# The softmax sums of the seventh head pair inverted straight out of PSUM, in an eight-core attention kernel

### What does this kernel compute?

```python
xn = layernorm(x)                                    # x: (4, 1024, 128)
k, q, v = (einsum('ihd,bpd->biph', W, xn) for W in (W_K, W_Q, W_V))     # 16 heads of 64
scores = einsum('biph,biqh->biqp', k, q)
attn = softmax((tril(scores) - 1e10 * (1 - mask)) / sqrt(64), axis=-1)  # causal
z = einsum('biph,biqp->biqh', v, attn)
s = einsum('df,bqf->bqd', W_O, z.transpose(0, 2, 1, 3).reshape(4, 1024, -1))
g = silu(relu(xn @ W1 + b1) @ W2 + b2)               # W1: 128x512, W2: 512x128
out = x + s * g
```

### What does the change do?

For pair 6 (PAIRS - 2) the product with ones takes 64 columns of ones over all 512 queries of each head, so that each sum stands on the 64 partitions of its head. DVE inverts the bank in two halves (RS) into a new tile `recip_next`, and GpSimd's Z.6 reads that. C.6, RA.6, RR.6, RB.6 and RC.6 are gone. GpSimd rounds the weights of chunks 2 and 3 (WH), which ScalarE did, and takes their low parts (WS), which DVE did. All five lists are new; of them the diff below shows some first and last lines.

```diff
 ORDER = {
     "pe": [
-        "D.0 X.0 D.1 D.2 D.3 D.4 X.1 KH K.0.0 Q.0 W1.1 B.0.0 B.0.1 W1.3 K.1.1 K.0.1 W1.0 V.0.2 B.0.2 B.0.3 K.2.0 W1.2",
...
-        "B.6.5 K.7.1 Q.7 K.7.0 V.1.2 V.1.7 L.3 L.4 B.7.0 S.5.1 S.5.2 S.5.3 S.5.4 S.5.5 B.7.1 PV.4.0 PV.4.1 PV.4.2",
-        "B.7.2 S.6.0 S.6.1 S.6.2 B.7.3 PV.4.3 PV.4.4 PV.4.5 B.7.4 S.6.3 S.6.4 B.7.5 S.6.5 PV.5.0 PV.5.1 PV.5.2 PV.5.3",
-        "PV.5.4 PV.5.5 S.7.0 S.7.1 S.7.2 PV.6.0 PV.6.1 PV.6.2 PV.6.3 PV.6.4 PV.6.5 L.5 L.6 S.7.3 S.7.4 S.7.5 PV.7.0",
-        "PV.7.1 PV.7.2 PV.7.3 PV.7.4 PV.7.5 LL.0 LL.1 O.0 O.1 O.2 O.3 O.4 O.5 O.6 LO.0 LO.1",
+        "D.0 D.1 D.2 D.3 X.0 X.1 D.4 KH K.0.0 Q.0 K.0.1 W1.0 W1.3 B.0.0 B.0.1 Q.1 W1.2 K.1.1 W1.1 B.0.2 V.0.3 B.0.3",
...
+        "PV.4.2 B.7.2 S.6.0 S.6.1 S.6.2 B.7.3 PV.4.3 PV.4.4 PV.4.5 B.7.4 S.6.3 S.6.4 B.7.5 S.6.5 PV.5.0 PV.5.1 PV.5.2",
+        "PV.5.3 PV.5.4 PV.5.5 L.5 S.7.0 S.7.1 S.7.2 S.7.3 S.7.4 S.7.5 O.0 O.1 O.2 O.3 L.6 PV.6.0 PV.6.1 PV.6.2 PV.6.3",
+        "PV.6.4 PV.6.5 LL.0 LL.1 PV.7.0 PV.7.1 PV.7.2 PV.7.3 PV.7.4 PV.7.5 O.4 O.5 O.6 LO.0 LO.1",
     ],
     "act": [
-        "DV.0 NN.0 DV.1 X.0 NN.1 W1S X.1 WS.0 K.0.0 Q.0 W1.1 WS.1 W1.3 K.1.1 K.0.1 W1.0 V.0.2 WS.2 K.2.0 W1.2 V.0.0",
...
-        "C.3 E.3 C.4 S.5.1 S.5.2 S.5.3 S.5.4 S.5.5 T.6 S.6.0 S.6.1 S.6.2 E.4 S.6.3 S.6.4 S.6.5 T.7 E.5 S.7.0 S.7.1",
-        "S.7.2 C.5 E.6 C.6 S.7.3 S.7.4 S.7.5",
+        "DV.0 DV.1 NN.0 NN.1 X.0 X.1 W1S K.0.0 WS.0 Q.0 K.0.1 W1.0 W1.3 WS.1 Q.1 W1.2 K.1.1 W1.1 V.0.3 EX K.2.1 K.1.0",
...
+        "S.5.3 S.5.4 C.3 C.4 E.3 S.5.5 T.6 S.6.0 S.6.1 S.6.2 S.6.3 E.4 S.6.4 S.6.5 T.7 C.5 S.7.0 S.7.1 S.7.2 S.7.3",
+        "E.5 S.7.4 S.7.5 E.6",
     ],
     "dve": [
-        "MO.0 MO.1 VA.0 NA.0 NB.0 MO.2 MO.3 VA.1 NA.1 NB.1 X.0 X.1 K.0.0 Q.0 B.0.0 B.0.1 K.1.1 W1S K.0.1 B.0.2 B.0.3",
...
-        "B.7.4 M.6.1 RR.4 M.6.2 B.7.5 M.6.3 M.6.4 T.7 M.6.5 M.7.0 M.7.1 M.7.2 M.7.3 RR.5 RR.6 M.7.4 M.7.5 G LL.0 LZ.0",
-        "LL.1 LZ.1 LP LO.0 LO.1",
+        "MO.0 MO.1 MO.2 VA.0 MO.3 NA.0 VA.1 NB.0 NA.1 NB.1 X.0 X.1 W1S K.0.0 Q.0 K.0.1 B.0.0 B.0.1 Q.1 K.1.1 B.0.2",
...
+        "M.4.5 M.5.0 B.6.3 B.6.4 B.6.5 M.5.1 T.6 M.5.2 B.7.0 M.5.3 B.7.1 M.5.4 M.5.5 B.7.2 B.7.3 RR.3 M.6.0 B.7.4",
+        "M.6.1 B.7.5 T.7 M.6.2 RR.4 M.6.3 M.6.4 M.6.5 G M.7.0 M.7.1 M.7.2 M.7.3 RR.5 M.7.4 RS.0 RS.1 M.7.5 LL.0 LL.1",
+        "LZ.0 LZ.1 LP LO.0 LO.1",
     ],
     "pool": [
-        "NP.0 FH FL NP.1 W1S WS.0 WS.1 A.0.1 A.0.2 A.0.3 A.0.4 A.0.5 A.1.1 A.1.2 A.1.3 A.1.4 A.1.5 A.2.1 A.2.2 A.2.3",
-        "A.2.4 A.2.5 A.3.1 A.3.2 A.3.3 A.3.4 A.3.5 Z.0 A.4.1 A.4.2 A.4.3 A.4.4 A.4.5 Z.1 A.5.1 A.5.2 A.5.3 A.5.4 Z.2",
-        "A.5.5 A.6.1 A.6.2 Z.3 A.6.3 A.6.4 A.6.5 Z.4 A.7.1 A.7.2 A.7.3 Z.5 Z.6",
+        "NP.0 NP.1 FH FL W1S WS.0 WS.1 WH.2 WS.2 A.0.1 A.0.2 A.0.3 A.0.4 A.0.5 A.1.1 WH.3 A.1.2 A.1.3 WS.3 A.1.4",
+        "A.1.5 A.2.1 A.2.2 A.2.3 A.2.4 A.2.5 A.3.1 A.3.2 A.3.3 A.3.4 A.3.5 A.4.1 A.4.2 Z.0 A.4.3 Z.1 A.4.4 A.4.5",
+        "A.5.1 A.5.2 A.5.3 A.5.4 A.5.5 Z.2 A.6.1 A.6.2 A.6.3 A.6.4 Z.3 A.6.5 A.7.1 A.7.2 A.7.3 Z.4 Z.5 Z.6",
     ],
     "sp": [
-        "RA.0 RB.0 RA.1 RC.0 RB.1 RA.2 RC.1 RA.3 RB.2 RB.3 RC.2 RA.4 RC.3 RB.4 RC.4 RA.5 RA.6 RB.5 RC.5 RB.6 RC.6",
+        "RA.0 RB.0 RA.1 RC.0 RB.1 RA.2 RC.1 RB.2 RC.2 RA.3 RA.4 RB.3 RC.3 RB.4 RA.5 RC.4 RB.5 RC.5",
     ],
 }
...
             if e[0] == "B":
                 return max_free, piece_no[e] + 1
             if e[0] == "L":
-                return sums_free, e[1] + 1
+                return (sums_free, e[1] + 1) if e[1] < PAIRS - 2 else (next_recip, 2)
             return free_of(e), halves_before[e] + 1
 
         ffn_through = (proj_full, use[("W2",)] + 1)
...
                     t = (2 * e[1] + 2) * EACH - 1
                     nc.gpsimd.tensor_scalar(x_nat[:, t, :], x_nat[:, t, :], rstd[:, t:t + 1], shift[:, t:t + 1],
                                             ALU.mult, ALU.add).then_inc(xn_pool, 1)
+                if e[0] == "WH":
+                    pool.wait_ge(w_in[e[1]], 16)
+                    nc.gpsimd.tensor_copy(w_hi[:, e[1]], w_raw[:, e[1]]).then_inc(w_hi_done[e[1]], 1)
                 if e[0] == "WS":
                     split_w(e[1])
                 if e[0] == "A":
...
                 if e[0] == "Z":
 
                     p = e[1]
-                    pool.wait_ge(r_in[p % 2], 32 * (p // 2 + 1))
+                    if p == PAIRS - 2:
+                        pool.wait_ge(next_recip, 2)
+                    else:
+                        pool.wait_ge(r_in[p % 2], 32 * (p // 2 + 1))
                     pool.wait_ge(z_out, p + 1)
-                    nc.gpsimd.tensor_tensor(z[:, p, :], z[:, p, :], recip_wide[p % 2], ALU.mult).then_inc(z_done, 1)
+                    by = recip_next[:, :] if p == PAIRS - 2 else recip_wide[p % 2]
+                    nc.gpsimd.tensor_tensor(z[:, p, :], z[:, p, :], by, ALU.mult).then_inc(z_done, 1)
 
         @block.tensor
         def _(pe):
...
                     p = e[1]
                     claim(e)
                     pe.wait_ge(summing, (p + 1) * SUMS)
-                    for k in range(4):
-                        last = mm(bank_of(e)[k * 32:(k + 1) * 32, 0:HALF], ones[:, 0:32],
-                                  acc[p % 2][:, k // 2, (k % 2) * (OWN // 2):(k % 2 + 1) * (OWN // 2)],
-                                  start=True, stop=True)
+                    if p == PAIRS - 2:
+                        for h in (0, 1):
+                            last = mm(bank_of(e)[lo_half(h), :], ones[:, :], acc[p % 2][:, h, :],
+                                      start=True, stop=True)
+                    else:
+                        for k in range(4):
+                            last = mm(bank_of(e)[k * 32:(k + 1) * 32, 0:HALF], ones[:, 0:32],
+                                      acc[p % 2][:, k // 2, (k % 2) * (OWN // 2):(k % 2 + 1) * (OWN // 2)],
+                                      start=True, stop=True)
                     last.then_inc(sums_full, 1)
                 if e[0] == "O":
 
...
                         last = mm(end[:, 0, :], wo_sb[:, p, :], z[:, p, :], start=(p == 0), stop=(p == LAST - 2))
                     else:
                         pe.wait_ge(exp_done, PAIRS * NS)
-                        pe.wait_ge(sums_free, LAST)
+                        pe.wait_ge(sums_free, LAST - 1)
+                        pe.wait_ge(next_recip, 2)
                         for i in (0, 1):
                             mm(finish[:, i, 0:WIDE[i]], wo_sb[:, p, :], z[:, p, ENDS[i]],
                                start=True, stop=False)
...
 
                     i = e[1]
                     pe.wait_ge(summing, LAST * SUMS + SUMS_AFTER[ADDED - 1])
-                    pe.wait_ge(sums_free, LAST)
+                    pe.wait_ge(sums_free, LAST - 1)
+                    pe.wait_ge(next_recip, 2)
                     pe.wait_ge(max_free, PAIRS * NB)
                     pe.wait_ge(exp_done, PAIRS * NS)
                     for h in (0, 1):
...
 
         @block.vector
         def _(dve):
-            def split_w(r):
-                dve.wait_ge(w_hi_done[r], 1)
-                nc.vector.tensor_tensor(w_lo[:, r], w_raw[:, r], w_hi[:, r].bitcast(F32), ALU.subtract)\
-                    .then_inc(w_lo_done[r], 1)
-
             nc.vector.memset(warm[:, :], 0.0).then_inc(warm_ready, 1)
 
             def moments(n):
...
                     dve.wait_ge(mask_in, 16)
                     nc.vector.tensor_scalar(b2_neg[:, 0:1], b2_sb[:, 0:1], -1.0, None, ALU.mult).then_inc(b2_done, 1)
                     nc.vector.tensor_copy(seen_ps[:, 0:STEP], mul_mask).then_inc(seen_ready, 1)
-                if e[0] == "WS":
-                    split_w(e[1])
                 if e[0] in ("K", "Q"):
                     p = e[1]
                     bank = bank_of(e)
...
                     p = e[1]
                     dve.wait_ge(sums_in[p % 2], 16 * (p // 2 + 1))
                     nc.vector.reciprocal(recip[p % 2][:, :], recip[p % 2][:, :]).then_inc(recip_done, 1)
+                if e[0] == "RS":
+                    i = e[1]
+                    half = slice(i * HALF, (i + 1) * HALF)
+                    dve.wait_ge(sums_full, PAIRS - 1)
+                    last = nc.vector.reciprocal(recip_next[:, half], bank_of(("L", PAIRS - 2))[:, half])
+                    last.then_inc(next_recip, 1)
                 if e[0] == "LL":
                     i = e[1]
```

More of the change, by code:

```diff
@@ L241, in attention_gated_by_ffn @@
         recip_last = sb("recip_last", [P, OWN])
+        recip_next = sb("recip_next", [P, OWN])
         warm = prob[:, 0, 0, :]
@@ L273, in attention_gated_by_ffn @@
         last_recip = sem("last_recip")
+        next_recip = sem("next_recip")
         eps_ready = sem("eps_ready")
```

### What did one profiled run look like?

How to read it: one execution, slowest core, us unless ns; L and a number is a source line. 1 busy time by engine, 2 the same in 40 slices (tenths; PEclk the granted TensorE clock), 3 DMA queues, 4 the chain that set the end, 5 groups by cost and what they waited for, 6 DMA issues and landing times.

```text
span 149.5 us, 3190 instructions; the slowest of 8 cores (148.8 to 149.5 us)
## 1 busy us (share of the span) xinstructions
PE 143.3 (96%) x1146; PEld 99.2 (66%) x1146; DVE 107.1 (72%) x285; ACT 98.9 (66%) x187; POOL 89.1 (60%) x89
## 2 busy tenths in 40 slices
PE   6799999999999999999999999999999999999990
PEld 4566665587756866774777886676847865688450
DVE  1869897658996786899789668977465822059983
ACT  3287899988786786688659886679877786250000
POOL 7465100004919099699638469996599999895220
PEclk9999999999999999999999999999999999999998
DMA  4898000000000000000002000200004020002102
GB/s 132 227 305 262 31 7 0 2 0 0 0 4 0 0 4 0 1 0 5 2 2 71 4 0 1 71 4 0 4 7 126 15 75 0 0 8 71 70 2 70
DMA packets 5371, 5.93 MB, mean 40 GB/s; under 512 B 2412, under 2 KB 3436, under 8 KB 5356
## 3 DMA queue, kind: packets, MB, share of 16 engines
q1 hardware_dynamic: 5068, 5.47, 12.5%
q10 hardware_dynamic: 288, 0.26, 0.5%
HBM read 5.41 MB, written 0.29 MB: 38 GB/s over the span
## 4 chain that ended last, share of the span: by engine, by line
PE 92%; DVE 3%; DMA 2%; issue 1%; ACT 0%; DVEq 0%
PE pair L633 25%; PE z_ps L649 21%; PE pair L608 10%; PE pair L494 5%; PE pair L509 4%; PE pair L499 4%; PE pair L671 4%; PE pair L574 3%; PE pair L575 2%; PE pair L576 2%; PE pair L659 2%; PE pair L595 2%; DMA tokens<-x 2%; PE z_ps L515 1%; PE pair L649 1%; PE pair L538 1%
## 5 line engine op out<-in xcount | busy, mean ns | idle before, releaser
L472 POOL TENSOR_TENSOR acc<-acc,prob 128x768 f32<-128x768 f32 (+5 forms) x44 | 52.1, 1183 | 12.7 <-DVE prob L936 8.3
L788 ACT ACTIVATE prob<-pair 128x896 f32<-128x896 f32 (+4 forms) x48 | 37.0, 812 | 13.6 <-PE pair L633 13.0
L649 PE MATMUL z_ps<-prob,vals 128*64 128x384 f32 (+7 forms) x248 | 34.1, 408 | 0.0
L649 PEld LDWEIGHTS z_ps<-prob,vals 128*64 128x64 f32 x248 | 15.6, 136 | 13.2 <-issue 10.0
L911 DVE CUSTOM_DVE_ANT_0 pair<-pair,consts_sb,part_max 128x256 f32<-128x256 f32 (+1 forms) x32 | 18.5, 623 | 7.0 <-PE pair L608 6.6
L911 DVE CUSTOM_DVE_ANT_0 pair<-pair,consts_sb 128x256 f32<-128x256 f32 (+1 forms) x32 | 17.1, 583 | 8.1 <-PE pair L608 7.9
L936 DVE SCALAR_TENSOR_TENSOR prob<-prob,seen_ps 128x128 f32<-128x128 f32 (+1 forms) x56 | 14.8, 294 | 11.3 <-ACT prob L788 11.3
L918 DVE TENSOR_REDUCE part_max<-pair 128x2 f32<-128x1024 f32 x16 | 19.1, 1221 | 4.1 <-PE pair L608 4.0
L709 ACT ACTIVATE less_max<-turned 4x128 fp32r<-4x128 f32 x64 | 19.7, 307 | 3.4 <-DVE turned L980 2.5
L633 PE MATMUL pair<-q_hi,k_lo 64*128 64x448 f32 (+7 forms) x128 | 20.7, 311 | 0.0
L465 POOL COPY acc<-prob 128x128 f32<-128x128 f32 x8 | 2.3, 291 | 30.7 <-DVE prob L936 30.5
(11 more groups left out here) (102 smaller groups left out, 230.9 us busy)
## 6 DMA issues: line engine op xcount, KB each, us to landing
tokens<-recip_rows SPq DMA_DIRECT2D x14, 128.0 KB, 3.2
early<-wqkv SPq DMA_DIRECT2D x3, 384.0 KB, 9.4
wo_sb<-wo SPq DMA_DIRECT2D x1, 512.0 KB, 8.5
tokens<-x ACTq DMA_DIRECT2D x2, 128.0 KB, 3.4
tokens<-x SPq DMA_DIRECT2D x2, 128.0 KB, 3.2
early<-w SPq DMA_DIRECT2D x1, 256.0 KB, 4.3
early<-wqkv SPq DMA_DIRECT2D x1, 256.0 KB, 5.4
w_sb<-w SPq DMA_DIRECT2D x1, 256.0 KB, 8.3
```

Of the source, the lines that this page charges most:

```text
L472: nc.gpsimd.tensor_tensor(a[:, :, q0:OWN], a[:, :, q0:OWN], prob[:, slot % RING, :, col:col + queries_of(j)], ALU.add)\
L649: last = mm(bank[lo_half(h), to:to + q1 - q0], vals[:, HOME[p // 2], j, (p % 2) * P + h * DH:(p % 2) * P + (h + 1) * DH], prob[:, (p * NS ...
L788: nc.scalar.activation(prob[:, slot % RING, :, 0:width], pair_of(e)[:, :, 0:width], ACT.Exp)\
```

### How long did it take before?

| | before |
|---|---|
| time, median of 3 runs | 151.42 us (151.25 to 151.54) |
| profiled execution's own time | 151.34 us |
| span in the profile, slowest core | 149.5 us (cores: 148.8 to 149.5) |
| PE busy | 143.3 us (96%) |
| PEld busy | 99.2 us (66%) |
| DVE busy | 107.1 us (72%) |
| ACT busy | 98.9 us (66%) |
| POOL busy | 89.1 us (60%) |
| chain that ended last | PE 92%, DVE 3%, DMA 2%, issue 1% |
| PE's waits that the trace names | 1.5, 0.7 and 0.2 us, all in the first slices |
| granted TensorE clock | 9 tenths or more of full speed in all slices but the last (8) |

### What was predicted before the run?

TensorE was taken to bound the kernel, busy 143.3 of 149.5 us. From 151.42 us, less 0.8 for the start, plus 0.37 for the wider sums, it forecast 151.0 us, between 150.1 and 152.0.

### Did it help?

Change in run time: +1.1%.

The changed kernel takes 153.0 us (152.92 and 153.03), the kernel before 151.34 us (median of 6). The ratio is 1.0109, 95% interval 1.0087 to 1.0130: 1.6 us slower, where 0.4 us faster was forecast. In the other timings of the changed kernel, its profiled execution among them, two or all four cores of one die ran at a granted clock of 0.83 and the kernel took 172 us; all that follows is read from cores at full clock, and the rows of the changed kernel are those of its core 7.

The account below looks back on a forecast made before the run.

Parts of the forecast that it names:

- What bounds the kernel: Whole kernel: TensorE, busy 143.3 of 149.5 us; only its own work, the start before it is fed and the end count.
- the new interleaving: TensorE's reordered lists, with GpSimd taking third and fourth chunk's weights: counted as nothing, 0.5 us either way.
- The start: Start of the kernel: VectorE's reordered moments bring the second half's token transpose from 8.83 to about 8.0, gaining about 0.8 us.
- The wide sums: Seventh pair's sums on TensorE: 512 queries in the 64-column form need about 0.87 us, 0.37 us more.
- The transfers, the copy and the small reciprocal: Work dropped by the change, the copy being ScalarE's: said not to be on the chain.
- The inversions: At the end VectorE inverts 512 columns, 2.5+0.9 us; the seventh pair's value products (4.03 us) cover it, half a microsecond spare.
- The rival, that VectorE would hold TensorE here: VectorE holds TensorE a microsecond near the end, start gains only 0.2, sums cost 0.37: 152.5 us; slower overall had 0.28.
- The tail of 5.5 us: End of the kernel: VectorE's last sums still follow the last pair's value products and an output product, so 5.5 us stays.
- GpSimd's weights: GpSimd takes the third and fourth chunk's weights where it was idle: counted as nothing.

### Why was the prediction wrong?

The main cause of the measured 1.6 us is the new order of the lists ahead of the tail. With the same products behind it, and counted from the first projection, TensorE reaches the point where the tail begins at 114.16 us instead of 113.13, 1.03 us later. Up to the last matmul the wide sums and the tail's own order add 0.44 us, and behind it 0.24 us more are lost. With the sums and the tail changed alone the kernel took about 151.8 us, 0.3 us over the kernel before (ratio 1.0021, interval 0.9995 to 1.0046), and its tail began at 113.13 us as before. Of the 0.8 us that a faster start was to give 0.3 came. With the old start put back into the changed kernel the tail begins 1.3 us later than before and not 1.03, so that is what the new order costs ahead of the tail. Against the forecast: 0.5 us of the start missing, 1.3 us for the order where nothing was counted, 0.1 us more for sums and tail, 0.2 us behind the last matmul, 2.1 us together, where the timed difference is 2.0.

Point by point:

- **What bounds the kernel.** TensorE, as said. But its busy time was taken for full use, and that was the step that failed: "TensorE was full there, so I count nothing, with 0.5 us either way for the new interleaving". The profile's busy time of TensorE holds its short waits, because the ends of matmuls are modelled. Up to pair 3's third maximum piece 1.3 us were lost (44.03 us against 42.71; 1.6 without the start's 0.3), in stretches that read 98 to 100% busy both before and after, and 0.3 us came back further on.
- **What the exchange of parts says.** With the old lists up to that piece put back into the changed kernel, it was at 42.71 us again, so it is the order that costs the 1.3 us there. But that mixture lost 1.2 us right behind the join and took 153.8 us, and the new lists up to that piece, put into the kernel before, took 155.2 us. What the order costs in all is therefore read from start times within the two kernels; no exchange of parts gave it back.
- **Why the order costs it.** TensorE may write only into a PSUM pair that ScalarE or VectorE has freed, and there are three. Where the new order puts products that need a pair close together, it waits for the engine that holds one. Relieving ScalarE of 2.5 us of copies, with TensorE's work untouched, made TensorE 0.3 us earlier in the changed kernel and 0.02 to 0.04 us earlier in the kernel before. Moving three products that need no pair ahead of two maximum pieces made these two 0.3 us quicker, and then left TensorE waiting 1.14 us for VectorE, so that the end came 1.3 us later. So about 0.5 us of the 1.3 is traced to pairs held by ScalarE or VectorE; the rest is spread over many steps, 0.05 to 0.2 us each, and was not tested step by step; that it has the same cause is argued, not shown. A rival, the time that TensorE loses when the tile of its matmuls changes, can't be the main part: up to that piece the two orders have 19 and 20 such changes, at 0.1 to 0.2 us each. The Trainium skill, Perfetto Trace Analysis, section Matmuls, says that independent matmul groups should rotate through PSUM banks so that one group's evacuation overlaps the next one's matmuls. The trace agrees: the three pieces in a row without cover cost 1.14 us.
- **The start, 0.8 us forecast.** It gave 0.3. The transpose of the first half (X.0) was to move from 6.39 to about 6.8 us; it was at 8.26 us on the core read, and at 6.9 to 8.3 over the cores (5.7 to 6.6 before). Three filler products that stood behind X.0 now stand ahead of it, each up to 0.85 us long, and the prediction did not count them: on five of the six cores at full clock X.0 starts right behind the last filler. On the sixth VectorE's data come 0.25 us later still, as the moments of the third part of the tokens, now ahead of the first half's variances, wait 1.97 us for a transfer that lands at 6.1 us. The transpose of the second half (X.1) did come 0.5 us earlier in the median (8.0 against 8.5), but the first projection no longer follows it: it needs ScalarE's copy of the first half, and starts 1.4 to 1.6 us behind the late X.0, at 9.0 us in the median as before. The gain of 0.3 us comes behind it, at the queries' projection, which waits less for the second half (0.70 us against 1.04). With the old start put back the kernel took 153.5 us instead of 153.0; the intervals overlap.
- **The wide sums, 0.37 us forecast.** Right in mechanism and nearly in size: the product took 1.01 us against 0.5 to 0.57.
- **The transfers, the copy and the small reciprocal.** Counted as nothing, and with the sums and the tail alone changed no gain shows: the end came 0.35 us later, about the price of the wide sums.
- **The inversions.** Right: 3.37 us, covered by the seventh pair's products with the values (3.88 us) without a gap. The rival, that VectorE would hold TensorE here, did not happen; its terms add up to 152.6 us, not to the 152.5 given.
- **The tail of 5.5 us.** It grew to 5.7 us on the core read. In front of VectorE's first sum behind the output product of pair 5 stand 0.4 us of issue, which are not there with the tail alone changed; their cause was not found.
- **GpSimd's weights.** Right: alone they changed nothing (ratio 0.9996).

### What carries over to other kernels?

When an engine is saturated by its busy time, compare the starts of the same work in two traces, not the busy shares: 1.3 us of loss stood inside 98 to 100% busy. A reordered list is a change of its own, and part of its price is where its buffers come free: here three products of 1.78 us that claimed no buffer had covered the 1.2 us that the reader took to free one. And what is moved ahead of a critical step, fillers too, must be over by the time its data come: here three fillers held the first transpose back by up to 1.6 us.

### What was not expected of the hardware?

From start to start a record of the same filler (128x256) takes 0.43 us up to a moment and 0.22 us behind it, the factor of two between TensorE's levels of 1.2 and 2.4 GHz, though the profile's rows show a granted clock of 1.00 from the span's start. That moment differs by core with the same code and the same start. Eight fillers in the changed kernel, two records each, timelines of TensorE on cores 0 and 2:

```profile
1.46 5.59 PE L524 MATMUL z_ps<-prob 128*128 128x256 f32 x16 [1.46 <-DVE prob L839]
```

```profile
1.46 6.71 PE L524 MATMUL z_ps<-prob 128*128 128x256 f32 x16 [1.46 <-DVE prob L839]
```

The spans of these cores are 150.2 and 151.2 us: from the first projection on all take 141.8 us, so the start decides which core is slowest.

TensorE also loses time where the tile of its matmuls changes (64*128 and 128*128 in the rows). Timeline of TensorE in the kernel before, a projection behind maximum pieces:

```profile
16.75 0.76 PE L608 MATMUL pair<-k_hi,q_hi 64*128 64x256 f32 x4
17.50 0.50 PE L494 MATMUL pair<-xh,w_hi 128*128 128x512 f32 x1
17.84 0.40 PE L499 MATMUL pair<-xh,w_lo 128*128 128x512 f32 x1
18.07 0.39 PE L509 MATMUL pair<-xl,w_hi 128*128 128x512 f32 x1
```

From start to start it is 0.34 us behind the change and 0.23 us after that. The two kernels have 52 and 51 changes of the tile ahead of the tail, so they are not the difference. The Trainium skill, TensorEngine Tiling (Array Packing), section Key Properties, says that changing the tiling mode drains TensorE. The trace agrees that this change costs time, 0.11 us in the product behind it.
